# Experts on sorted row tiles instead of all experts on all tokens, in a one-layer language tower

**Trace summary.** One profiled execution on the slowest core, in us unless ns is written; L12 is line 12 of the kernel. 1 busy time (PEld: TensorE's weight loads), 2 busy tenths in 40 slices (PEclk: granted clock), 3 DMA queues, 4 the chain that ended last, 5 costly groups with the idle time before them and its releaser, 6 DMA issues.

```text
span 344.6 us, 4309 instructions
## 1 busy us (share of the span) xinstructions
PE 309.6 (90%) x1446; PEld 244.2 (71%) x1446; DVE 229.9 (67%) x422; ACT 129.7 (38%) x201; POOL 124.9 (36%) x107
## 2 busy tenths in 40 slices
PE   0577976979799999999799999998899999999996
PEld 0356754858578778888578778886777777877784
DVE  5576889896978996306978995368445997364231
ACT  5133953851471731222572631214365421112210
POOL 6788869857600354002600352008000451001220
PEclk9999898999999999999999999999999999999999
DMA  3275520022000001100000001100000001100002
GB/s 111 82 265 176 201 62 1 7 77 79 0 3 0 0 2 61 61 0 0 0 0 0 0 0 61 63 1 0 0 3 0 0 2 61 61 3 0 0 30 91
DMA packets 6591, 13.47 MB, mean 39 GB/s; under 512 B 1738, under 2 KB 2073, under 8 KB 6576
## 3 DMA queue, kind: packets, MB, share of 16 engines
q1 hardware_dynamic: 4352, 10.05, 8.1%
q0 software_dynamic: 1792, 2.91, 3.1%
q10 hardware_dynamic: 432, 0.33, 0.3%
HBM read 10.90 MB, written 4.19 MB: 44 GB/s over the span
## 4 chain that ended last, share of the span: by engine, by line
PE 65%; DVE 16%; issue 7%; POOL 5%; DMA 1%; ACT 0%; DVEq 0%; POOLq 0%
PE ring L281 14%; PE ring L283 13%; PE ring L282 13%; PE rows L281 5%; PE rows L283 5%; PE rows L282 5%; DVE chan L837 3%; DVE normed L796 3%; PE turn L312 2%; PE ring L404 2%; POOL hidden L1173 2%; POOL rstd L1203 2%; DVE chan L854 1%; PE turn L343 1%; DVE ffn_lo L959 1%
## 5 line engine op out<-in xcount | busy, mean ns | idle before, releaser
L1226 POOL TENSOR_TENSOR xg_lo<-prod,xg_hi 128x512 fp32r<-128x512 f32 x20 | 33.8, 1696 | 85.8 <-ACT xg_hi L652 85.8
L281 PE MATMUL ring<-x_hi,ffn_hi 128*128 128x512 f32 x144 | 58.5, 406 | 0.0
L283 PE MATMUL ring<-x_hi,ffn_lo 128*128 128x512 f32 x144 | 56.3, 391 | 0.0
L282 PE MATMUL ring<-x_lo,ffn_hi 128*128 128x512 f32 x144 | 56.2, 391 | 0.0
L281 PE MATMUL ring<-xg_hi,win_hi 128*128 128x512 f32 (+1 forms) x108 | 41.0, 380 | 0.0
L1200 POOL TENSOR_SCALAR rstd<-moments 128x4 f32<-128x4 f32 (+1 forms) x9 | 2.4, 264 | 104.7 <-DVE moments L773 104.6
L283 PE MATMUL ring<-xg_hi,win_lo 128*128 128x512 f32 (+1 forms) x108 | 39.6, 367 | 0.0
L282 PE MATMUL ring<-xg_lo,win_hi 128*128 128x512 f32 (+1 forms) x108 | 39.6, 366 | 0.0
L281 PEld LDWEIGHTS ring<-x_hi,ffn_hi 128*128 128x128 f32 x144 | 27.0, 188 | 8.2 <-issue 2.9
L796 DVE TENSOR_SCALAR normed<-hidden,moments,rstd 128x512 f32<-128x512 f32 (+1 forms) x32 | 26.2, 839 | 9.0 <-POOL rstd L1203 8.7
L281 PE MATMUL rows<-ffn_hi,xg_hi 128*128 128x512 f32 x80 | 32.2, 403 | 0.0
(11 more groups left out here) (147 smaller groups left out, 624.5 us busy)
## 6 DMA issues: line engine op xcount, KB each, us to landing
out<-hidden SPq DMA_DIRECT2D x16, 256.0 KB, 2.0
hidden<-w_ffn SPq DMA_DIRECT2D x4, 512.0 KB, 5.8
decay<-w_in SPq DMA_DIRECT2D x2, 512.0 KB, 4.7
mix<-w_in SPq DMA_DIRECT2D x2, 512.0 KB, 6.8
prod<-w_ffn SPq DMA_DIRECT2D x2, 512.0 KB, 3.6
chan<-w_ffn SPq DMA_DIRECT2D x1, 512.0 KB, 3.7
chan<-proj ACTq DMA_DIRECT2D x1, 256.0 KB, 4.8
latents<-codebook,image_idx POOLq DMA_INDIRECT x16, 2.6
```

What stands on the lines that cost most here:

```text
L281: pe.matmul(acc, w_hi, x_hi, start=first, stop=False)
L282: pe.matmul(acc, w_hi, x_lo, start=False, stop=False)
L283: return pe.matmul(acc, w_lo, x_hi, start=False, stop=last)
L1226: pool.tensor_tensor(xg_lo[:, c, :], prod[:, c % 3, :], xg_hi[:, c, :].bitcast(F32), ALU.subtract)\
```

**Old kernel.**

| | before |
|---|---|
| time, median of 3 runs | 346.47 us (346.38 to 346.52) |
| profiled execution: span | 344.6 us |
| TensorE busy | 309.6 us, 90% of the span |
| VectorE busy | 229.9 us, 67% |
| ScalarE busy | 129.7 us, 38% |
| GpSimd busy | 124.9 us, 36% |
| granted TensorE clock, mean | 0.990 |
| HBM | 10.90 MB read, 4.19 MB written |

**Task.**

```python
# x: 2 x 1024 token ids; D = 512, 8 experts, F = 64, LoRA rank 16, top 2 of 8
h = where(text, tok_emb[x], codebook[x - 8000] @ proj_w.T)
u = layernorm(h)
gates = u @ W_in.T                        # 512 -> 1024
a = exp(-8 * sigmoid(gates[..., 512:]) * softplus(a_param))
b = sqrt(1 - a * a) * sigmoid(gates[..., :512]) * u
h = h + linear_scan(a, b)                 # along the tokens of a sequence
v = layernorm(h)
w = top2(softmax(v @ G))                  # weights of the two chosen experts, else 0
out = sum_e w[e] * (silu(v @ gate_w[e].T) * (v @ up_w[e].T)) @ down_w[e].T
out += sum_e w[e] * (v @ lora_A[e].T) @ lora_B[e].T
h = h + out
```

**Modification.** The dense experts go. The second normalised rows `x2` are turned in plain float32, and the router's scores are taken from them. Small VectorE operations and matmuls with constant matrices then count, for every token and each of its two experts, its place among that expert's rows. GpSimd scatters each block's rows to these places in a DRAM buffer `xs` (8 indirect DMAs a block). The experts run on 39 tiles of 128 such rows, in three groups of 9, 8 and 22; which rows and which expert's weights a tile takes is read from a table that is computed on the chip, by a register load on SyncE and on TensorE. Each tile's result is written to DRAM (`ys`), and for each tile of tokens two indirect DMAs bring back the rows of its two experts, which VectorE adds with their weights. The expert weights are no longer split; up and down products are plain float32 matmuls. Norms after the first block, and the copy of the projected rows, move from VectorE to ScalarE. The loops over blocks are unrolled, gate chunks take three PSUM banks in place of four, and `chan` and the first norm's high and low parts have two buffers each.

```diff
+            def dispatch(b):                    # GpSimd
+                pool.wait_ge(sorted_step, SORT * b + 6)
...
+                for j in range(TT):
+                    for n in range(2):
+                        at = n * TT + j
+                        pool.indirect_dma_start(out=xs, out_offset=bass.IndirectOffsetOnAxis(
+                                ap=place[:, b, at:at + 1], axis=0), in_=x2[:, j, :], ...
```

```diff
             for b in range(1, NB):              # GpSimd
...
+                if b >= 2:
+                    dispatch(b - 2)
+                rstd_2(b - 1)
+            dispatch(2)
+            rstd_2(3)
+            dispatch(3)
+            for t in range(NT):
+                fetch(t)
```

```diff
+            def up(s, at):                      # TensorE
+                for k in range(KC):
+                    mm = pe.matmul(ring[s % 2][:, 0:GW], xt_T[s % 2][:, k * P:(k + 1) * P],
+                                   w1[:, bass.ds(at + k * GW, GW)], ...
+            def down(s, at):
+                pe.matmul(ring[2][:, :], h_T[:, s % 2, :], w2[:, bass.ds(at, D)], ...
+            for s in range(NS + 3):
+                if s < NS:
+                    if s in FIRST:
+                        pe.wait_ge(cell_step, CELL * stage_of(s) + TABLED)
+                    at[s] = pe.value_load(slot_entry(s, 1), min_val=0, max_val=(E - 1) * WE)
+                    turn_x(s)
+                if 1 <= s <= NS:
+                    up(s - 1, at[s - 1])
+                if 2 <= s <= NS + 1:
+                    turn_h(s - 2)
+                if s >= 3:
+                    down(s - 3, at[s - 3])
...   # turns, router, counts and tables of blocks 2 and 3 between the tiles
```

```diff
+            for s in range(NS + 3):             # ScalarE
+                if s < NS:
+                    copy_x(s)                   # 128x512 out of PSUM
...
+                if 1 <= s <= NS:
+                    silu(s - 1)                 # tanh 128x64, copy 128x16
+                if 2 <= s <= NS + 1:
+                    copy_h(s - 2)               # 80x128
+                if s >= 3 and on_act(s - 3):
+                    evict(s - 3)                # even tiles of the first 17, else VectorE
```

```diff
+            def fetch(t):                       # GpSimd, 2 gathers a token tile
+                for n in range(YB):
+                    pool.wait_ge(y_out[n], 16 * ((after + YB - 1 - n) // YB))
...
+            def combine(t):                     # VectorE
+                    dve.scalar_tensor_tensor(hidden[:, t, :], yg[i % 4], top_w[:, b, n, j, :],
+                                             hidden[:, t, :], ALU.mult, ALU.add)
```

More of the change, by code:

```diff
@@ L41 @@
 TT = BT // P
+NT = T // P
 KC = D // P
@@ L110, in tower_program @@
         ap_sb = sb("ap_sb", [P, 12])
[L111 to L123, removed]
+        route = sb("route", [P, 5, TT, E])
@@ new lines, in tower_program @@
+        chosen_T = sb("chosen_T", [CH, NB, P])
+        shift = sb("shift", [P, 1])
+        fetch_at = sb("fetch_at", [P, NB, 2 * TT])
+        fetch_idx = sb("fetch_idx", [P, NB, 2 * TT], I32)
+        cells = sb("cells", [P, P])
+        ages = sb("ages", [P, 2, NT])
+        cell1 = sb("cell1", [P, 8])
+        left = sb("left", [P, 1])
+        pick = sb("pick", [P, 32])
+        table = sb("table", [1, 3, 64], I32)
+        ident = const[:, 0:P]
+        below = const[:, C_U:C_U + P]
+        iota = const[:, C_IOTA:C_IOTA + 32]
@@ new lines, in tower_program @@
+        cell_hot = const[:, C_HOT:C_HOT + E]
+        rank = const[:, C_RANK:C_RANK + TT * E].rearrange("p (t e) -> p t e", t=TT)
+        proj_raw = chan[1][:, 0, :]
+        zero_rows = chan[1][:, 1, :]
+        xt = [chan[0][:, n, :] for n in range(4)]
+        xt_T = [latents[:, n * 8:(n + 1) * 8, :].rearrange("p t q -> p (t q)") for n in range(2)]
+        ysb = [normed[:, n, :] for n in range(YB)]
+        yg = [decay[:, n, :] for n in range(KC)]
+        ring = [ctx.enter_context(nc.psum_tensor(f"ring{n}", [P, BT], F32)) for n in range(3)]
@@ L137, in tower_program @@
+        latents_in = [sem(f"latents_in{b}") for b in range(NB)]
+        dispatched = [sem(f"dispatched{b}") for b in range(NB)]
+        x_in = [sem(f"x_in{n}") for n in range(4)]
+        y_out = [sem(f"y_out{n}") for n in range(YB)]
+        y_in = [sem(f"y_in{n}") for n in range(4)]
         stored = sem("stored")
@@ L220, in tower_program, with x1_bank @@
         win_stage = [decay[:, 0:2, :], decay[:, 2:4, :], mix[:, 0:2, :], mix[:, 2:4, :]]
[L221 to L233, removed]
+        def x1_bank(b, j):
+            return rows[j - 2] if b == 0 and j >= 2 else turn[j % 2]
         def win_raw(m):
@@ L239, in win_part, with stage_of, slot_entry, on_act @@
             return w[:, m, :, :].rearrange("p k f -> p (k f)")
[L241 to L248, removed]
+        def stage_of(s):
+            return 2 if s >= FIRST[2] else 1 if s >= FIRST[1] else 0
+        def slot_entry(s, what):
+            g = stage_of(s)
+            at = 32 * what + s - FIRST[g]
+            return table[0:1, g, at:at + 1]
+        def on_act(s):
+            return s < FIRST[2] and s % 2 == 0
+        def evicted_before(s):
+            act = sum(on_act(n) for n in range(s))
+            return act, s - act
+        def combine_after(t):
+            return max(FIRST[2] + E, 2 * (t + 1) + E - 1)
+        def combine_step(t):
+            step = 0
+            for n in range(t + 1):
+                step = max(step + 1, combine_after(n) + 6)
+            return step
         block = ctx.enter_context(nc.Block())
@@ L272, in _ @@
-            with sp.Fori(0, T // P) as t:
-                sp.wait_ge(finished, t + 1)
-                sp.dma_start(out[t], hidden[:, t, :]).then_inc(stored, 16)
-            sp.wait_ge(stored, 16 * (T // P))
+            sp.wait_ge(text_in[1], ROWS_IN)
+            sp.wait_ge(latents_in[1], ROWS_IN)
+            sp.dma_start(w1[:, :], w_up).then_inc(w1_in, 16)
+            sp.dma_start(w2[:, :], w_down).then_inc(w2_in, 16)
+            sp.wait_ge(pool_set, 6)
+            for e in range(E):
+                sp.dma_start(xs[e * REG:e * REG + P, :], zero_rows).then_inc(padded, 16)
@@ new lines, in _, with load_x @@
+            sp.wait_ge(padded, 16 * E)
+            def load_x(s):
+                g = stage_of(s)
+                if s == FIRST[g]:
+                    sp.wait_ge(cell_step, CELL * g + TABLED)
+                    for b in range(g + 2):
+                        sp.wait_ge(dispatched[b], 2 * ROWS_IN)
+                    if g == 0:
+                        sp.wait_ge(scan_turned, 3 * TT)
+                row = sp.value_load(slot_entry(s, 0), min_val=0, max_val=ROWS - P)
+                if s >= 4:
+                    sp.wait_ge(xt_turned, s - 3)
+                sp.dma_start(xt[s % 4], xs[bass.ds(row, P), :]).then_inc(x_in[s % 4], 16)
@@ L278, in _ @@
+            for s in range(NS + 20):
+                while gone < min(NS, s - 4 if s in FIRST else s - 7):
+                    store_y(gone)
+                    gone += 1
+                if s < NS:
+                    load_x(s)
+                for t in range(NT):
+                    if combine_step(t) == s - 5:
+                        store_out(t)
+            sp.wait_ge(stored, 16 * NT)
         @block.tensor
@@ new lines, in turn_back @@
+            def turn_back(b, t):
+                if t == 0:
+                    pe.wait_ge(scanned, KC * (b + 1))
+                    if b < 2:
+                        pe.wait_ge(latent_T_ready, b + 4)
+                    else:
+                        pe.wait_ge(x2_copied, TT * (b - 1) + 3)
+                elif t == 1 and b > 0:
+                    pe.wait_ge(x2_copied, TT * (b - 1) + 4)
+                elif t == 1:
+                    pe.wait_ge(x1_lo_ready, TT + 4)
+                else:
+                    pe.wait_ge(mixed, TT * b + t - 1)
+                for c in range(KC):
+                    mm = pe.transpose(turn[t % 2][:, c * P:(c + 1) * P],
+                                      chan[b % 2][:, c, t * P:(t + 1) * P], ident)
+                mm.then_inc(scan_turned, 1)
@@ new lines, in turn_2 @@
+            def turn_2(b, j):
+                pe.wait_ge(normed2, TT * b + j + 1)
+                if j >= 2:
+                    pe.wait_ge(x2_copied, TT * b + j - 1)
+                elif b < 2:
+                    pe.wait_ge(x1_lo_ready, TT * (b + 2) + j + 3)
+                else:
+                    pe.wait_ge(mixed, TT * b + j + 3)
+                for c in range(KC):
+                    mm = pe.transpose(turn[j % 2][:, c * P:(c + 1) * P],
+                                      x2[:, j, c * P:(c + 1) * P], ident)
+                mm.then_inc(x2_turned, 1)
@@ new lines, in spread_shift, with find_shift @@
+            def spread_shift():
+                pe.wait_ge(shift_step, 8)
+                pe.matmul(depth_shift, shift_e, const[:, C_STEP:C_STEP + 16],
+                          start=True, stop=True).then_inc(shift_spread, 1)
```

(318 more changed lines are left out.)

1290 lines of the change are left out of this document (637 added, 653 removed).

**Predicted.** The prediction took TensorE to bound the kernel where the change acts, in the dense expert stages. Gate stages 179, tiles 125, routing 14 and the end 14 us summed to 332 us, range 300 to 368.

**Outcome.** Run time went up by 27.2%.

The changed kernel takes 440.69 us (median of 4 runs, 438.65 to 441.52) against 346.43 us: a ratio of 1.272, 95% interval 1.268 to 1.276. It is slower by 94 us, on the side that the prediction did not forecast and outside its range. The profiled execution's span is 439.1 us.

What follows compares the result with a forecast made beforehand.

Steps and rivals of the forecast that it cites:

- the sum of 332 us: Whole changed kernel: gate stages 179, tiles 125, routing between tiles 14 and the end 14 us.
- The dense experts cost 190 us, all on the path: Four dense expert stages of the kernel before: about 190 us on the path, leaving 346 - 190 = 156 us.
- the sum priced 9 us of it: Gate stages: turns that hid among the experts come in, 3 blocks at 3 us, +9 us.
- A tile takes 3.2 us, 125 us in all: Sorted expert tiles: TensorE needs at least 2.1 us each; handoffs, register loads and single buffers make it 3.2; 39 tiles, 125 us.
- The part of it by float32 columns: Up and down products of a tile: 4 x 144 columns up and 512 down, an estimated 1.3 us at the transposes' price.
- Routing of blocks 2 and 3 between the tiles costs 14 us: Between tiles: chains of some forty dependent steps at 0.19 us, with scatters to wait for before two groups, +14 us.
- Gate stages end at 179 us: Before the tiles: 156 us left, -10 in block 0, +9 for turns, +12 each in blocks 2 and 3.
- The 10 us taken off block 0: Block 0 loses the splitting of expert weights, said to fill VectorE and GpSimd for 34 of its 41 us: -10 us.
- The eight scatters that I charged with 12 us: Blocks 2 and 3: GpSimd scatters at 1.3 us ahead of the second norm's deviation hold up ScalarE too, +12 us each.
- The end costs 14 us: After the tiles: last store, gather, adds, output store, DMAs about 2 us each, behind 32 GpSimd gathers at 1.3 us: +14 us.
- The strongest way to the slower side: Tiles pass three engines in fixed order and take 4.2 us instead of 3.2: 39 us more, 371 us; slower had chance 0.35.

**Why the prediction was wrong.**

The main cause: the stages with dense experts were 190 us in which TensorE was busy nearly all the time, and behind them VectorE, ScalarE and GpSimd did the norms, the recurrence and the routing for nothing. The sorted tiles need little more than half of the dense products' TensorE time (2.39 us each where nothing else holds them up, 93 us for 39), but the change put three serial chains on the path: a sort in dozens of small steps, a gather of text rows that waits until the projected rows are in place, and gathers from DRAM at the end. TensorE's idle time rose from 35 to 142.7 us, while its busy time fell by only 13.2 us, being partly at a lower granted clock (mean 0.825 instead of 0.990). Taking the sort's steps out gave 53.5 us back, halving the last gathers 17.1 us, gathering the text rows early 10.7 us, all three together 84.1 us of the 94 us. How much of this came through the clock, which rose from 0.75 to 0.81 among the first 19 tiles when the sort was out, was not separated.

Against the sum of 332 us the profiled 439.1 us is 107 us more: 48.5 us in the gate stages, 47.5 us in the tiles with the routing between them, 11 us at the end. The largest single miss is the sort, priced at 14 us between the tiles and at nothing ahead of them; without it the kernel took 53.5 us less.

Point by point:

- "The dense experts cost 190 us, all on the path": right for the stages, too much for what went. The expert products were 3 x 144 up and 3 x 80 down matmuls (one group of each three shown), which followed each other at 0.23 us:

```profile
L281 PE MATMUL ring<-x_hi,ffn_hi 128*128 128x512 f32 x144 | 58.5, 406 | 0.0
L281 PE MATMUL rows<-ffn_hi,xg_hi 128*128 128x512 f32 x80 | 32.2, 403 | 0.0
...
29.21 0.40 PE L282 MATMUL ring<-x_lo,win_hi 128*128 128x512 f32 x1
29.45 0.39 PE L283 MATMUL ring<-x_hi,win_lo 128*128 128x512 f32 x1
```

  That is an estimate of 155 us, with the spreading of the expert weights (20 matmuls at 0.42 us) some 163 us. The rest of these stages was routers, turns and projections, which mostly stayed, and the sum priced 9 us of it.
- "A tile takes 3.2 us, 125 us in all": the pace was better, 2.39 us with TensorE always busy. The part of it by float32 columns was too low: 1.84 us for up and down (0.98 and 0.86) instead of 1.3. The Trainium skill, page "FP8 and Floating Point Precision", section "TensorE Precision Notes", says that true FP32 takes four passes through the array. The trace agrees: 512 plain float32 columns took 0.86 us, matmuls of 512 float32r columns follow each other at 0.23 us (starts at 29.21, 29.45 and 29.68 us of the kernel before), 3.7 times. Transposes at 0.154 us were a poor measure for products. Over all 39 tiles, waits and lower clock included, the stretch was 186.5 us, 4.8 us a tile.
- "Routing of blocks 2 and 3 between the tiles costs 14 us": this is the step that failed most. The steps' own price was right, about 0.2 us each. But I added them to a stream of tiles as if only their own length counted. The first 19 rounds of TensorE's program (each turns one tile and finishes an earlier one) took 120 us, where 19 x 2.39 = 45 us were the tiles' work: 75 us more. With the sort out they took 88 us, so 32 us of it went with the sort (through the clock too, which rose to 0.81), and the rest goes with what else was left between the tiles (block 3's recurrence, add-back, norm, the router of two blocks) and with the lower clock. By an estimate the clock of 0.75 cost some 22 us of the 120: TensorE was busy for 87.4 us of them, half of the time at half the clock. The rest was not split further.
- "Gate stages end at 179 us": 227.5 us, with two chains left out. The sort of blocks 0 and 1 with the first table was left out of the sum; without it the first tile came 22 us earlier. The text gather behind the copy of projected rows was not seen at all: 15.6 us for block 2 from that copy to the norm's turn, and the first tile came 11.8 us earlier when this was undone. With both out (and half of the last gathers) it came at 195.9 us, still 17 us later than 179, and that remainder was not traced; work of the old expert stages that stayed is one candidate. The 10 us taken off block 0 rested on a wrong reading: VectorE and GpSimd were busy for 34 us of that stretch with all their work, and splitting expert weights was 9.2 and 5.4 us of it (writes of `ffn_lo` from 26 to 67 us of the kernel before). The eight scatters that I charged with 12 us ahead of the second norm in each of two blocks are issued in 10 us, and the trace shows a wait of 7.6 us in each of two blocks for copies that stand behind the roots and two table loads of 1.28 us in ScalarE's program; what these are worth was not tried.
- "The end costs 14 us": 25.1 us after the last tile, and the window of 30 us before it holds five tiles and the three that drain, for which 2.39 us a tile and a drain of some 4 us would be 16. A gather landed in 4.8 us, while I had priced every DMA at 2 us from an output store that ran by itself, and with four buffers each gather waits for an earlier one's add.
- The strongest way to the slower side was named as a tile of 4.2 us. The time went that way, but by waits where tiles meet the chains and by the lower clock there, not by each tile's own handoffs: where no chain was met, a tile took 2.39 us.

The rivals: leaving out three quarters of the up products (29 us of work at the full clock) gave 6.9 us. That does not clear the tiles' arithmetic, since the granted clock fell with it (0.75 to 0.59 in the first 19 rounds) and TensorE's busy time by 14.2 us only; what speaks against it as the main cause is that 15 tiles in a row ran at 2.39 us, a pace at which all 39 take 93 us. Putting dummy transposes into 49 us of waits ahead of the tiles raised the clock in that stretch from 0.87 to 0.94 and gave 3.9 us, so there the clock is a consequence. Among the tiles this was not tried, and the clock's share of the loss there stays open.

**What to carry to other kernels.**

Before replacing a stage in which one engine is busy throughout, list what the other engines do behind it, and add these chains at full length to the sum of the new kernel: work that costs nothing behind 47 us of matmuls is the path once these are gone. Take off only the work that goes, not the whole stage that it stands in. Price a data-dependent sort by its longest chain across engines, per place where the stream must wait for it, and not by its steps. A DRAM round trip is priced at the landing time that it has beside the traffic it meets (4.8 us here, not 2.0), and the number of its buffers belongs in the sum.

**What the runs showed of the hardware that was not expected.**

GpSimd and VectorE slowed each other. While GpSimd added two SBUF tiles for block 1, VectorE's product of two SBUF tiles took up to 1.72 us and its scan 2.20 us; right after GpSimd's last addition (it ended at 74.1 us) the same took 0.66 and 1.22 us. VectorE's timeline, first beside GpSimd, then without it:

```profile
71.25 1.72 DVE L1001 TENSOR_TENSOR chan<-chan,mix 128x512 f32<-128x512 f32 x1
73.00 2.20 DVE L1010 TENSOR_TENSOR_SCAN chan<-decay,chan 128x512 f32<-128x512 f32 x1
75.13 0.66 DVE L1001 TENSOR_TENSOR chan<-chan,mix 128x512 f32<-128x512 f32 x1
75.82 1.22 DVE L1010 TENSOR_TENSOR_SCAN chan<-decay,chan 128x512 f32<-128x512 f32 x1
```

GpSimd's four additions took 7.79 us there and 5.15 us in block 2. The Trainium skill, page "SBUF — State Buffer", section "SBUF: two separate sides", says that the pair of ports which the two share is an exclusive lock, for which a VectorE operation with two SBUF inputs contends with a GpSimd operation that reads SBUF. The trace agrees: both slowed operations read two SBUF tiles, and both engines lost time, with VectorE's two steps 2.0 us longer together for each of two channels.

Leaving work out of TensorE's tiles lowered its granted clock: with a quarter of the up products the mean over the first 19 rounds was 0.59 instead of 0.75, and over the next 15 it was 0.89 instead of 1.00. In the first 19 rounds TensorE was idle for 33 us in both; with less to do between these waits it spent more of the stretch at the lower of its two levels.
